# Giving a key bank back after its second copy, and taking the keys' absolute maximum from SBUF

**Profiler page.** One profiled execution on the slowest core, in us unless ns is written; L12 is line 12 of the kernel. 1 busy time (PEld: TensorE's weight loads), 2 busy tenths in 40 slices (PEclk: granted clock), 3 DMA queues, 4 the chain that ended last, 5 costly groups with the idle time before them and its releaser, 6 DMA issues.

```text
span 4357.9 us, 60739 instructions; the slowest of 8 cores (4350.4 to 4357.9 us)
## 1 busy us (share of the span) xinstructions
PE 4215.2 (97%) x20816; PEld 1983.2 (46%) x20816; DVE 1814.2 (42%) x3230; ACT 1072.6 (25%) x1362; POOL 202.6 (5%) x342
## 2 busy tenths in 40 slices
PE   5998999999999999999999999999999999999999
PEld 3444444444444444444444444444444444444444
DVE  4324766666665332332332332342243343233233
ACT  3332128888889422000000000000000000000000
POOL 0001110000000000000000000000000000000000
PEclk9999999999999999999999999999999999999999
DMA  9375210000003745345346336438635535534533
GB/s 216 101 154 130 78 51 21 20 22 22 21 21 72 220 152 93 63 77 98 58 71 97 65 65 96 72 59 201 109 68 98 106 68 92 93 59 75 99 59 97
DMA packets 109893, 374.43 MB, mean 86 GB/s; under 512 B 10656, under 2 KB 55840, under 8 KB 83104
## 3 DMA queue, kind: packets, MB, share of 16 engines
q0 software_dynamic: 43920, 227.82, 32.5%
q1 hardware_dynamic: 58768, 136.43, 9.8%
q10 hardware_dynamic: 6912, 6.29, 0.5%
HBM read 545.88 MB, written 52.43 MB: 137 GB/s over the span
## 4 chain that ended last, share of the span: by engine, by line
PE 89%; DVE 5%; ACT 2%; issue 2%; DMA 1%; DVEq 0%; ACTq 0%; POOL 0%; SPq 0%; POOLq 0%
PE psW L623 20%; PE psW L628 20%; PE bank L643 15%; PE psW L425 6%; PE psW L597 5%; PE stg L643 5%; PE psW L525 4%; PE psW L495 4%; PE bank L542 3%; PE stg L473 2%; ACT pring L986 2%; PE bank L552 2%; DMA xring<-x 1%; PE stg L464 1%; DVE kab L732 1%
## 5 line engine op out<-in xcount | busy, mean ns | idle before, releaser
L623 PE MATMUL psW<-xn,wgu 128*128 128x512 bf16 x4096 | 925.8, 379 | 2.9 <-ACT xn L1014 1.7
L628 PE MATMUL psW<-xn,wgu 128*128 128x512 bf16 x4096 | 925.8, 379 | 0.0
L877 DVE TENSOR_TENSOR gated<-silu,psW 128x512 bf16<-128x512 f32 x256 | 176.1, 688 | 1576.0 <-PE psW L628 1566.5
L1026 ACT ACTIVATE silu<-psW 128x512 f32<-128x512 f32 x256 | 152.9, 597 | 2461.1 <-PE psW L623 2461.0
L643 PE MATMUL bank<-wd_bf,gated 128*128 128x512 bf16 x3072 | 704.8, 379 | 0.0
L986 ACT ACTIVATE pring<-psW,bnd 128x1024 bf16<-128x1024 f32 (+3 forms) x640 | 609.9, 983 | 135.7 <-PE psW L525 87.6
L623 PEld LDWEIGHTS psW<-xn,wgu 128*128 128x128 bf16 x4096 | 400.5, 98 | 486.4 <-issue 3.5
L628 PEld LDWEIGHTS psW<-xn,wgu 128*128 128x128 bf16 x4096 | 400.9, 98 | 483.2
L901 DVE TENSOR_TENSOR x<-bank,x 128x512 f32<-128x512 f32 x744 | 513.1, 692 | 129.0 <-DVE x L901 108.6
L643 PEld LDWEIGHTS bank<-wd_bf,gated 128*128 128x128 bf16 x3072 | 300.6, 98 | 362.4
L542 PE MATMUL bank<-pring,vbuf 128*128 128x512 bf16 (+3 forms) x1280 | 340.7, 348 | 0.0
(11 more groups left out here) (112 smaller groups left out, 2464.2 us busy)
## 6 DMA issues: line engine op xcount, KB each, us to landing
wgu<-wgu POOLq DMA_DIRECT2D x128, 1024.0 KB, 33.2
wd_bf<-wdT POOLq DMA_DIRECT2D x128, 512.0 KB, 12.2
xring<-x SPq DMA_DIRECT2D x32, 1024.0 KB, 9.9
x<-x SPq DMA_DIRECT2D x16, 1024.0 KB, 10.5
y<-x SPq DMA_DIRECT2D x15, 1024.0 KB, 12.3
attn_sc<-astage SPq DMA_DIRECT2D x64, 128.0 KB, 1.8
wo_bf<-wo POOLq DMA_DIRECT2D x16, 512.0 KB, 14.9
x_sc<-x SPq DMA_DIRECT2D x8, 1024.0 KB, 5.1
```

The costliest lines, as they stand in the source:

```text
L623: mm = e.matmul(psW[:, s * 512:(s + 1) * 512], wgu[k % 8][:, dcx * 128:(dcx + 1) * 128], xn2[:, dcx * TH + s * 512: dcx * TH + (s + 1) * 512],
L628: mm = e.matmul(psW[:, (2 + s) * 512:(3 + s) * 512], wgu[k % 8][:, D + dcx * 128: D + (dcx + 1) * 128], xn2[:, dcx * TH + s * 512: dcx * T ...
```

**Old kernel.**

- three timed runs, us: 4361.54, 4379.98, 4704.49
- median, us: 4379.98
- profiled execution: its time, us: 4359.79
- profiled execution: span of the slowest core, us: 4357.9
- TensorE busy, share of the span: 97%
- VectorE busy, share of the span: 42%
- ScalarE busy, share of the span: 25%

**Reference program.**

```python
kv_comp = hidden_states @ Wkva
c_kv, k_pe = (kv_comp[..., :KV_LORA], kv_comp[..., KV_LORA:])
kv = (c_kv @ Wkvb).reshape(b, s, H, NOPE_DIM + V_DIM)
k_nope, v = (kv[..., :NOPE_DIM], kv[..., NOPE_DIM:])
k_full = jnp.concatenate([k_nope, k_pe_b], axis=-1)
scores = jnp.einsum('bhqd,bhkd->bhqk', q_full, k_full) * scale
probs = jax.nn.softmax(jnp.where(causal, scores, min), axis=-1)
attn = jnp.einsum('bhqk,bhkd->bhqd', probs, v)
```

**Change tried.** The bank's release (`sKev`) moves from the reduction to the second copy. The reduction over the bank becomes two reductions of 64 partitions over the copies in SBUF, behind a wait for that same semaphore, and they count on a semaphore of their own, `sKabs`. The final maximum over the eight columns waits for `sKabs`. The start of a pair's scores waits for `sKev`, as before.

```diff
@@ -728,11 +728,15 @@
                         e.wait_ge(sS, pair_last[P - 2] + 1)
                     ks = slice(k * 512, (k + 1) * 512)
                     e.tensor_copy(out=keven[P % 2][0:64, ks], in_=a[0:64, 0:512])
-                    e.tensor_copy(out=kodd[P % 2][64:128, ks], in_=a[64:128, 0:512])
-                    e.tensor_reduce(kab[:, (P % 2) * 8 + k:(P % 2) * 8 + k + 1], a[:, 0:512], axis=AX.X, op=ALU.max,
-                                    apply_absolute_value=True).then_inc(sKev, 1)
+                    e.tensor_copy(out=kodd[P % 2][64:128, ks], in_=a[64:128, 0:512]).then_inc(sKev, 1)
+                    e.wait_ge(sKev, kind_no[ev])
+                    kc = (P % 2) * 8 + k
+                    e.tensor_reduce(kab[0:64, kc:kc + 1], keven[P % 2][0:64, ks], axis=AX.X, op=ALU.max,
+                                    apply_absolute_value=True)
+                    e.tensor_reduce(kab[64:128, kc:kc + 1], kodd[P % 2][64:128, ks], axis=AX.X, op=ALU.max,
+                                    apply_absolute_value=True).then_inc(sKabs, 1)
                     if k == NK - 1:
-                        e.wait_ge(sKev, kind_no[ev])
+                        e.wait_ge(sKabs, kind_no[ev])
                         e.tensor_reduce(kmx[:, P % 2:P % 2 + 1], kab[:, (P % 2) * 8:(P % 2) * 8 + NK], axis=AX.X,
                                         op=ALU.max).then_inc(sKmax, 1)
                         e.wait_ge(sKmax, P + 1)
```

**Forecast.** It expected VectorE to fill up in attention's key half: a gain of 32 us, less some 35 us given back, makes +3 us on 4371 us. It predicted 4373 us, likeliest within 4346 to 4398 us.

**Effect.** Change in run time: +0.59%.

The changed kernel is slower: 4383.86 us at the lowest of 21 runs against 4356.35 us at the lowest of 21 of the kernel before, and a ratio of 1.0059 (95% interval 1.0045 to 1.0073). The profiled executions differ alike, 4383.0 against 4357.9 us of span, 25.1 us. The medians of all the runs, 4388.35 and 4609.38 us, can't be set against each other: in many executions one die ran at a lower granted clock, and the ratios leave those out.

What follows compares the result with a forecast made beforehand.

Steps and rivals of the forecast that it cites:

- held back in the key half by the reduction over the bank: Key half in attention: TensorE waited 31.9 us in 56 waits for the reduction to let the key bank go.
- each of the two reductions would take 0.68 us: On VectorE, each key event: 64 partitions of bf16 in SBUF estimated at 0.68 us, time going with the 512 columns.
- VectorE nearly fills up: Key half: 6.2 us more VectorE work, on 32.7 of 43 us busy, makes TensorE wait for pair sums and masks.
- 35 us (5 us in each of seven pairs): Key halves: time given back as TensorE's waits for pair sums and masks, some 35 us in all.
- nearly all: Key half: the share of the gain expected to be given back as waits of TensorE for pair sums and masks.
- a gain of 32 us: Key halves: gain from taking the reduction out of TensorE's waits for the bank, at most the 31.9 us waited.
- 4371 us, the middle of two runs: Whole kernel: the starting time of the sum, a middle of the two near runs, to which +3 us was added.
- the value half would stay: Value half of each pair in attention: it has no such key event, so its time stays.

**Why the prediction was wrong.**

Main cause: the change cures TensorE's wait for the key bank by giving VectorE a second reduction in each key event, in the half of each pair where VectorE has little room, and in front of work that TensorE needs next. With the early release and a single reduction (which leaves out the odd head's maximum, so it serves as a probe and not as a kernel to use) the seven key halves of attention took 235.5 us; with the two reductions of the change 271.5 us. So the second reduction costs 36.0 us, the early release alone gives 9.9 us (245.4 before to 235.5), and the sum, 26.1 us slower, is what was measured in the traces (25.1 us of span, ratio 1.0059). Two more kernels bear it out. The same two reductions moved to the half of each pair that makes the values, behind the value copies, brought the key halves to 216.3 us and the kernel to 4326 us. The same two spread over the next two units of the key half, and not in one block behind the copies, brought them to 253.2 us and the kernel to 4361 us; so both count, the amount of the work in that half and its standing in one block.

Point by point:

- That TensorE is held back in the key half by the reduction over the bank was right, and the early release does remove most of that wait: 31.9 us fell to 10.5 us, now for the second copy.
- That each of the two reductions would take 0.68 us was right: 678 and 682 ns. The Trainium skill, page "VectorE: DVE Perf Modes", section "The perf-mode tier table (the rule you actually need)", lists `tensor_reduce` as 1x for bf16 in SBUF and for PSUM alike; the trace agrees, with 0.68 us for 512 columns of bf16 in SBUF and 0.69 us for 512 of fp32 in PSUM. Half the partitions of each reduction buy nothing back.
- That VectorE nearly fills up, and TensorE then waits for masks and pair sums, was right: 13.2 us for masks, 9.4 for pair sums, and 10.5 for normalisations, which the prediction didn't name. VectorE went from 28.2 of 35.0 us to 34.0 of 38.7 a half. Its room was smaller than the rows read beforehand made it: their window of 43 us took in 8 us of the value halves beside it, and the half itself left 6.8 us of idle time against some 6.2 of added work.
- The price was given as 35 us (5 us in each of seven pairs), and the second reduction cost 36.0 us. That this came so close is partly luck: no row gave the 5 us, and with the bank given back late, as before, the same added reduction cost 23.6 us (269.0 us of key halves against 245.4). The text before the sum spoke of giving back "nearly all" of 32 us, which is less than the 35 that the sum used.
- The step that failed is "a gain of 32 us": the 31.9 us of waits, named as "at most", were put into the sum in full. With early release and one reduction the gain was 9.9 us, under a third. The bank came back one reduction sooner, but 10.9 us of the wait were for the copies, which stay, and TensorE then stood 5.7 us at normalisations and 2.5 us at pair sums that it had not waited for before. A sum of -9.9 + 36.0 would have forecast 26 us slower; the forecast of 3 us slower came from that term. Two smaller things are off in the sum: it starts from 4371 us, the middle of two runs, where the kernel before took 4356.35 us at the lowest, and 4371 and 3 make 4374, not 4373. The changed kernel's lowest time, 4383.86 us, lies inside the range of 4346 to 4398 us, helped by the start, which was some 15 us high; that the change would cost 26 us was not foreseen.
- With two reductions the early release gives nothing at all: with late release and the added reduction the key halves took 269.0 us, with early release 271.5 us. VectorE was busy alike in both (33.9 and 34.0 us in the first half), and TensorE waited for it about as long, 43.5 and 43.6 us, in the one mostly for the bank, in the other mostly for masks, pair sums and normalisations. That VectorE's order of work sets the pace in both is read from this, not shown by a run of its own.
- That the value half would stay was right, 70.2 us before and after. It had room: with both reductions moved into it, it took 10 us more of VectorE's work at 70.0 us, and the kernel fell to 4326 us.

What stays open: the early release with two reductions is 2.5 us longer than the late one with the added reduction. It is no matter of one core: the changed kernel's eight cores show 271.5 to 272.8 us, cores 0 to 3 of the other 268.6 to 269.0. The granted clock was below 1.00 in four halves of the one trace and three of the other, which by the figures below is worth some 0.4 us, an estimate. The rest is open.

**What to carry to other kernels.**

A wait says what can be gained at most; what is gained is set by the next thing due, so look at what the released engine would meet, and at who owes it. Before moving a reduction off a PSUM bank, count it in instructions of the engine that does it, by columns and not by partitions: two over 64 partitions cost twice one over 128. An engine at 80% of a stretch (28.2 of 35.0 us) had no room here for a fifth more work that stood ahead of what others waited for; the same work in the neighbouring stretch, where the engine was busy 41 of 70 us, was free. Where you read such a share, let the window end where the stretch ends.

**What the runs showed of the hardware.**

- A VectorE instruction that waits on a semaphore counted by the one right before it starts 0.10 to 0.11 us after that one's end (in the changed kernel, copy 1090.10 + 0.69, reduction at 1090.90); the second reduction, which has no such wait, starts 0.01 us after the first one's end. Over the trace of the changed kernel it is 7.0 us of idle time before 64 such reductions.
- After a reduction from SBUF over all 128 partitions, or over the lower 64, the mask or pair sum behind it started before the reduction's recorded end: 0.60 us after the start of one of 0.69 (1050.19 and 1050.79, with one reduction over 128) and of one of 0.67 (857.18 and 857.78, with the two reductions spread). After one on the upper 64, the next stood until its end: 0.71 us after the start of one of 0.68 (858.22 and 858.93, the same kernel). The seven normalisations behind a reduction over 128 partitions from SBUF started 0.72 us after it as well (654.94 and 655.66, with one reduction); they read PSUM, which the copy before had read from partition 64 on. So the second reduction costs more than its own length: from the first copy to what follows the reductions it was 2.89 us in the changed kernel (853.58 to 856.47) and 2.09 us with one reduction over 128 partitions (1048.70 to 1050.79), 0.80 us for an instruction of 0.68. The Trainium skill, page "VectorE: DVE Perf Modes", section "Two Vector instructions with no wait between them", says that an instruction is held until all earlier ones are done when its operands start in another group of 32 partitions than the last ones in that memory. The traces agree in all of these cases.
- The granted clock of TensorE was 1.00 in every key half of the kernel before, and so it was with one reduction, with the two spread and with the two in the value half. With late release and the added reduction it was 0.96 in three of the seven, and in the changed kernel in four, a mean between the levels of 2.4 and 1.2 GHz, after halves in which TensorE had stood longer (31.0 of 38.7 us busy against 30.5 of 35.0):

```profile
853.58:891.92 38.34, 31.24 (x155) 13.84 (x157) 34.00 (x70) 25.82 (x29) 0.00 (x0) 1.00 0.16 38
962.33:1001.44 39.11, 32.63 (x155) 14.35 (x157) 34.01 (x71) 25.88 (x29) 0.00 (x0) 0.96 0.14 38
```

TensorE was busy 1.4 us more for the same work. The four halves at 0.96 took 38.95 us on average, the three at 1.00 took 38.57 us (38.34 to 38.71), so by estimate the clock accounts for about 4 x 0.38 = 1.5 of the 26.1 us.
